# One projection for queries and one for keys in the last attention, with the parts on DVE, GpSimd and the first batches moved

## The chip, the cores and the metric

The kernel runs on one core of one Trainium2 chip. The metric is the device time of one execution in microseconds. Engines: PE is TensorE, DVE is VectorE, ACT is ScalarE, POOL is GpSimd, SP is SyncE, which here only issues DMAs.

## The reference, cut to what matters

The reference is two layers, each of a mixer and a feed-forward gate. The change lies in the attention of the second layer and in the feed-forward part ("experts", a soft mixture with slots) that runs ahead of it. For 16 batches of 512 positions and 128 channels, 16 heads of 8:

```python
def apply_rope(x, rope):
    x1, x2 = (x[..., ::2], x[..., 1::2])
    cos = rope[..., ::2]
    sin = rope[..., 1::2]
    return jnp.concatenate([x1 * cos - x2 * sin, x1 * sin + x2 * cos], axis=-1)
q = apply_rope(proj(Wq, bq), rope)
k = apply_rope(proj(Wk, bk), rope)
v = apply_rope(proj(Wv, bv), rope)
scores = jnp.einsum('bhqd,bhkd->bhqk', q, k) / math.sqrt(hd)
probs = jax.nn.softmax(scores, axis=-1)
out = jnp.einsum('bhqk,bhkd->bhqd', probs, v)
out = apply_rope(out, -rope)
out = out.transpose(0, 2, 1, 3).reshape(B, N, DIM)
return out @ Wo.T + bo
```

The result is multiplied by silu of the experts' output and added to the residue.

## The kernel before, in words

Each engine has a program of its own, in which the order of its work is written out by hand; semaphores tie them together. The kernel runs norm, convolution, two local attentions with their feed-forward parts, then `Experts` (a loop over `b` from -4 to 15, one batch an iteration) and last `Full`, the attention of this case. Work of `Full` that comes early is put into the loop of `Experts` as a "guest" at numbered places (`guest(b, place)`).

**A batch of Full.** Scores are computed twice: once by query rows to find each row's maximum (`maximum(b, u)`, `u` = 0 to 63: 16 heads times 4 query tiles; a bf16 matmul of 75 rows on PE, L1751, and a `tensor_reduce` on DVE, L2000), and once by key rows for the exponentials (`weigh`, PE L1807, and ACT L1934), from which the outputs are summed (`apply`, PE L1817, four column groups at a time). The negated maxima come into the second matmul as three more rows of the queries: they are transposed (`fold`, PE L1800, DVE L2032), split into three bf16 parts on POOL (L1680 to L1686), and ACT issues the DMAs that store them and put them under the queries (`fold_out`, `fold_back`).

**The loop.** Iteration `b` has 64 slots. Each slot does one `weigh` of batch `b` and one `maximum` of batch `b + 1`; every four slots (a half) are closed by an `apply`. Maxima use PSUM banks 0 to 2 in turn, so PE may be three of them ahead of DVE; weighs use banks 3 to 5 (three ahead of ACT), the apply groups bank 7. Everything else shares bank 6, one user after another: PE waits before each until the former content has been read (`bank_six`). These others are, at the slots of before: projections of batch `b + 2` (2, 5, 22, 28), folds (3, 35), values of `b + 1` (36), the transposes for the division of each quarter (10, 26, 42, 58), and of batch `b - 1` the transposes back (`flip_back`, 21) and the output projection (`project`, 23).

**Queries and keys.** For each of `s` = 0 (queries) and 1 (keys) there are two fp32 projections, one of the even and one of the odd channels, each with its channels twice (`WA` holds four matrices). `v_heads` (DVE L1984) adds the bias and multiplies by a table: part `n` = 0 gives (x1 cos, x1 sin), part 1 gives (-x2 sin, x2 cos). POOL adds the two (L1623). The sum is split into three bf16 parts: ACT casts (L1893, at slot 8 or 31), POOL subtracts (L1628), ACT casts (L1898, slot 11 or 34), POOL subtracts (L1634). SP then stores the parts in DRAM in three DMAs (L1568), waits for them, and loads them stacked as 72 rows (`h_qs`, `h_ks`, L1572, 1152 KB). The queries' SP work stands ahead of the store of batch `b - 1` and the two loads of the residue and the gate, the keys' work behind these.

**POOL** in iteration `b`: fold of the second half, parts of the queries of `b + 2`, then the rotation back of batch `b - 1` (`unturn`) and the end of its sum (`project`), parts of the keys, fold, rotation of the values (`g_values`), gate.

**The front.** In experts' iteration 14 the guests project queries, keys and values of batch 0, all through bank 0; in iteration 15 they do 10 maxima of batch 0 (`FIRST = 10`). After the experts the other 54 follow, with the four projections of batch 1 among them; then the loop starts.

## Time and profile before

| what | value |
|---|---|
| median of 3 runs | 2995.86 us (2991.87 to 2996.12) |
| profiled execution, its time | 2995.9 us |
| profiled execution, its span | 2994.1 us |
| PE busy | 2782.8 us (93%) |
| DVE busy | 2246.5 us (75%) |
| ACT busy | 1797.8 us (60%) |
| POOL busy | 1480.0 us (49%) |
| mean granted clock of PE | 0.978 |

The shares are over the whole span; `Full` is its last 930 us or so, and its stages must be read by themselves. Busy time of PE counts pipelined matmuls whose ends are modelled, so it is read beside the distance of their starts.

### The profile page before, as it was taken

Reading aid. Unit: us, or ns where it says so; the run is one execution under the profiler, and the core shown is the slowest. Engines: PE = TensorE matmul, PEld = TensorE weight load, DVE = VectorE, ACT = ScalarE, POOL = GpSimd, SP = SyncE. Lnnn points to the kernel's source line nnn. Section 1 sums busy time; section 2 is a strip of 40 time slices with the busy share of each in tenths; the row PEclk is TensorE's granted clock in tenths of the full one; section 3 lists DMA queues with packets and bytes.
Section 4 is the critical chain, followed back from the end, with each engine's and each line's share of the span. In section 5 each row is a group of like instructions: output and inputs, shape, how many; then the busy total and the mean of one; then the engine's idle time right before and its main releaser. Section 6 shows DMA issues by size and latency. Waiting matters only on the chain.

```text
span 2994.1 us, 55793 instructions
## 1 busy us (share of the span) xinstructions
PE 2782.8 (93%) x20844; PEld 1509.8 (50%) x20844; DVE 2246.5 (75%) x4504; ACT 1797.8 (60%) x4753; POOL 1480.0 (49%) x1899
## 2 busy tenths in 40 slices
PE   5889999997987999998997999998999999999997
PEld 4745666664434666665443665664233333333332
DVE  6568899874778899885567666655888888888882
ACT  4237677664325677675334666652577777767776
POOL 5059898983339998995231111112244344344332
PEclk9999999999999999999998999999899999999999
DMA  6611111111001111111001101103433334243230
...
DMA packets 165821, 173.55 MB, mean 58 GB/s; under 512 B 22123, under 2 KB 153365, under 8 KB 161045
## 3 DMA queue, kind: packets, MB, share of 16 engines
...
q14 instruction: 105, 0.86, 0.1%
...
## 4 chain that ended last, share of the span: by engine, by line
PE 78%; DVE 8%; ACT 7%; issue 4%; POOL 3%; DMA 1%; POOLq 0%; SPq 0%; DVEq 0%; ACTq 0%
PE ps L1817 8%; PE ps L1807 8%; PE ps L104 7%; PE ps L1751 7%; PE ps L579 6%; PE ps L630 4%; PE ps L616 4%; PE ps L648 4%; PE ps L608 3%; PE ps L594 3%; PE ps L917 3%; PE ps L907 3%; PE ps L926 3%; PE ps L1150 2%; ACT l_pm L681 2%
## 5 line engine op out<-in xcount | busy, mean ns | idle before, releaser
L2000 DVE TENSOR_REDUCE h_mx<-ps 128x1 f32<-128x512 f32 x1024 | 647.9, 682 | 87.6 <-PE ps L1751 87.1
L1934 ACT ACTIVATE h_pt<-ps 128x512 f32<-128x512 f32 x1024 | 548.9, 601 | 203.3 <-PE ps L1807 201.8
L681 ACT ACTIVATE l_pm<-ps,l_nmx 128x128 f32<-128x128 f32 x1024 | 360.6, 379 | 204.9 <-DVE l_nmx L780 204.9
L1751 PE MATMUL ps<-h_ks,h_qs 75*128 75x512 bf16 x1024 | 396.0, 389 | 11.2 <-DVE h_mx L2000 5.2
L1807 PE MATMUL ps<-h_qs,h_ks 75*128 75x512 bf16 x1024 | 386.8, 383 | 2.9 <-ACT h_pt L1934 2.6
L555 POOL TENSOR_TENSOR l_t<-l_t 128x1024 f32<-128x1024 f32 x128 | 303.8, 2373 | 143.7 <-DVE l_t L745 143.7
L519 POOL TENSOR_TENSOR l_pm<-l_pm,l_rc 128x1024 f32<-128x1024 f32 x128 | 243.1, 1899 | 116.9 <-DVE l_rc L797 115.5
L1817 PE MATMUL ps<-h_pt,h_va 128*32 128x512 f32 x2048 | 272.4, 604 | 0.0
L579 PE MATMUL ps<-l_wq,R 128*128 128x512 f32 x512 | 244.6, 600 | 18.9 <-DVE l_t L745 17.0
L548 POOL TENSOR_TENSOR l_t<-l_t,l_inv 128x1024 f32<-128x1024 f32 x128 | 243.8, 1905 | 0.0
L1807 PEld LDWEIGHTS ps<-h_qs,h_ks 75*128 75x128 bf16 x1024 | 98.5, 97 | 283.2 <-ACT h_pt L1934 182.1
L671 ACT ACTIVATE l_sq<-ps 128x512 f32<-128x512 f32 x256 | 153.1, 600 | 130.2 <-DVE l_t L745 81.6
L681 ACT ACTIVATION_READ_ACCUMULATOR l_pm<-ps,l_nmx 128x1 f32 x1024 | 222.7, 217 | 0.0
L737 DVE TENSOR_TENSOR l_t<-ps,l_tc 128x512 f32<-128x512 f32 x256 | 171.1, 668 | 49.2 <-PE ps L579 47.6
L1130 POOL TENSOR_TENSOR e_eb<-e_eb,e_rb 128x2048 f32<-128x2048 f32 x16 | 57.6, 3602 | 274.6 <-DVE e_rb L1440 274.6
L780 DVE TENSOR_REDUCE l_nmx<-ps 128x4 f32<-128x512 f32 x256 | 164.0, 682 | 36.2 <-PE ps L630 33.7
L745 DVE TENSOR_TENSOR l_t<-ps,l_ts 128x512 f32<-128x512 f32 x256 | 174.2, 681 | 2.2 <-POOL l_t L555 1.4
L1751 PEld LDWEIGHTS ps<-h_ks,h_qs 75*128 75x128 bf16 x1024 | 100.6, 98 | 140.6 <-DVE h_mx L2000 64.6
L579 PEld LDWEIGHTS ps<-l_wq,R 128*128 128x128 f32 x512 | 96.8, 193 | 147.5 <-issue 121.7
L608 PEld LDWEIGHTS ps<-ident_s,l_pm 128*128 128x128 f32 x1024 | 119.0, 141 | 101.2 <-issue 69.0
L608 PE MATMUL ps<-ident_s,l_pm 128*128 128x128 f32 x1024 | 138.4, 275 | 30.5 <-ACT l_vt L693 23.1
L104 PE MATMUL ps<-ident_s,l_t 128*128 128x128 f32 x1024 | 142.8, 283 | 21.1 <-POOL l_t L548 20.9
...
## 6 DMA issues: line engine op xcount, KB each, us to landing
...
```

The costliest lines, as they stand in the source:

```text
L104: ins_ = pe.e.transpose(out[:, 128 * c:128 * c + 128], ins(c), ident)
L519: g.e.tensor_tensor(self.PM[:, k], self.PM[:, k], bc(self.rc[:, k, :], (2, 128)), ALU.mult).then_inc(s["scaled"], 1)
L548: g.e.tensor_tensor(t, t, bc(self.inv[:, b % 2, 16 * c:16 * c + 16], (2, 64)), ALU.mult).then_inc(s["unit"], 1)
L555: g.e.tensor_tensor(t, t, self.T2[:, u % 2, :], ALU.add).then_inc(s["mixed"], 1)
L579: ins = pe.e.matmul(self.k.ps[:, bank + h, :], self.R[:, b, c * 128:c * 128 + 128], self.WQ[:, h * 512:h * 512 + 512], start=True, stop=True)
L608: ins = pe.e.transpose(ps[:, 6 + half, 128 * w_:128 * w_ + 128], self.PM[:, k, 4 * half + w_, :], self.ident)
L681: ins = a.e.activation(self.PM[:, k, w8, :], ps[:, 4 + half, 128 * (w8 % 4):128 * (w8 % 4) + 128], ACT.Exp, bias=self.nmx[:, k, w8:w8 + 1] ...
L1751: pe.e.matmul(self.k.ps[:, at % 3, :], self.QS[k][:, h, 128 * qt:128 * qt + 128], self.KS[k][:, h, :], start=True, stop=True).then_inc(sel ...
L1807: pe.e.matmul(ps[:, 3 + at % 3, :], KS[k][:, h, 128 * kt:128 * kt + 128], QS[k][:, h, :], start=True, stop=True).then_inc(self.weighed, 1)
L1817: ins = pe.e.matmul(ps[32 * j:32 * j + 32, 7, :], self.VA[:, k, at:at + 32], self.PT[:, key % 2, j, n, :], start=(kt == 0), stop=(kt == 3) ...
L1934: a.e.activation(self.PT[:, key % 2, j, n, :], ps[:, 3 + at % 3, :], ACT.Exp, scale=1.0 / math.sqrt(8.0)).then_inc(self.exp, 1)
L2000: v.e.tensor_reduce(self.mx[:, b % 2, u:u + 1], self.k.ps[:, at % 3, :], AX, ALU.max, negate=True).then_inc(self.maxed, 1)
```

## The change

`WA` now holds two matrices, one for the queries and one for the keys, with the x1 channels in rows 0 to 63 and the x2 channels in rows 64 to 127. One projection gives both. DVE makes three instructions of it: part 0, all 128 rows times (cos, cos); parts 1 and 2, 64 rows each, times (sin, -sin), written to the other half of the rows. POOL adds as before. In the loop the two projections stand at slots 13 and 28, their parts on DVE at 13, 15, 17 and 28, 30, 33; ACT's casts move from 8, 11 to 20, 24 and from 31, 34 to 37, 41; fold, values and one division move from 35, 36, 42 to 38, 40, 44, and the maxima's DMAs with them. POOL rotates batch `b - 1` back before the queries' parts. In the front batch 0 is projected in iteration 13; 28 maxima of batch 0 and the projections of batch 1 (through bank 3) are guests of iteration 15, spread over more and new places; batch 1's parts are stored before the end of the experts, and loaded behind it.

```diff
@@ Experts.tensor: guests at more places
+            guest(b, 2)
             if ahead:
                 look(b + 1, "B", 2)
             if here:
                 across(b, "A", 0)
+            guest(b, 3)
...
                 up(b, 0)
+                guest(b, 4)
                 across(b, "A", 1)
+                guest(b, 5)
                 up(b, 1)
-            guest(b, 2)
+            guest(b, 6)
...
@@ Full
-    FIRST = 10
+    FIRST = 28
...
+    def sp_out(self, sp, b, s):
...
+            sp.wait_ge(self.rested, 2 * b + s + 1)
+            sp.wait_ge(self.qk_back[k], self.qk_base[k] + 48 * (b // 3))
+            for n in range(3):
...
+    def sp_back(self, sp, b, s):
...
+            sp.wait_ge(self.qk_out[s], 48 * (b + 1))
+            sp.wait_ge(self.weighed, 64 * (b - 2))
...
     def early_sync(self, sp):
...
+            if b == 13:
+                self.sp_parts(sp, 0, 0)
             if b == 14:
-                self.sp_parts(sp, 0, 0)
+                self.sp_parts(sp, 0, 1)
             if b == 15:
-                self.sp_parts(sp, 0, 1)
+                self.sp_out(sp, 1, 0)
...
     def sync(self, sp):
+        self.sp_out(sp, 1, 1)
         self.experts.over(sp)
+        self.sp_back(sp, 1, 0)
+        self.sp_back(sp, 1, 1)
+        self.sp_constants(sp, 1)
+        self.sp_constants(sp, 2)
...
@@ Full.gpsimd
         for b in range(NB + 1):
             fold(b, 1)
+            if b:
+                unturn(b - 1)
             self.g_heads(g, b + 2, 0)
             self.g_first(g, b + 2, 0)
             self.g_others(g, b + 2, 0)
             if b:
-                unturn(b - 1)
                 project(b - 1)
...
@@ Full.pe_heads, early_tensor
-            pe.e.matmul(self.k.ps[:, bank, :], self.WA[:, 2 * s + n, :], self.XT2[:, b, :],
+            pe.e.matmul(self.k.ps[:, bank, :], self.WA[:, s, :], self.XT2[:, b, :],
                         start=True, stop=True).then_inc(self.hm, 1)
...
+        heads = {0: 0, 6: 1}
+        maxima = {1: (0, 4), 2: (4, 6), 3: (6, 8), 4: (8, 10), 5: (10, 12), 6: (12, 14), 7: (14, 16), 8: (16, 18),
+                  9: (18, 20), 10: (20, 22), 11: (22, 28)}
+        following = {1: 0, 9: 1}
...
@@ Full.tensor, the loop
-                if slot == 2:
-                    heads(b + 2, 0, 0)
                 if slot == 3:
                     fold(b, 1)
-                if slot == 5:
-                    heads(b + 2, 0, 1)
                 if slot == 10 and b:
                     divide(b - 1, 3)
+                if slot == 13:
+                    heads(b + 2, 0)
                 if slot == 21 and b:
                     flip_back(b - 1)
-                if slot == 22:
-                    heads(b + 2, 1, 0)
                 if slot == 23 and b:
                     project(b - 1)
                 if slot == 26:
                     divide(b, 0)
                 if slot == 28:
-                    heads(b + 2, 1, 1)
-                if slot == 35:
+                    heads(b + 2, 1)
+                if slot == 38:
                     fold(b + 1, 0)
-                if slot == 36:
+                if slot == 40:
                     values(b + 1)
-                if slot == 42:
+                if slot == 44:
                     divide(b, 1)
@@ Full.scalar, the loop
-                if slot == 9:
+                if slot == 10:
                     fold_out(b, 1)
-                if slot == 16:
+                if slot == 18:
                     fold_back(b, 1)
-                if slot == 41:
+                if slot == 45:
                     fold_out(b + 1, 0)
-                if slot == 48:
+                if slot == 54:
                     fold_back(b + 1, 0)
-                if slot == 8:
+                if slot == 20:
                     first_part(b + 2, 0)
-                if slot == 11:
+                if slot == 24:
                     other_parts(b + 2, 0)
...
-                if slot == 31:
+                if slot == 37:
                     first_part(b + 2, 1)
-                if slot == 34:
+                if slot == 41:
                     other_parts(b + 2, 1)
@@ Full.v_heads, early_vector
         if b < NB:
-            v.wait_ge(self.hm, 4 * b + 2 * s + n + 1)
-            v.wait_ge(self.rested, 2 * b + s)
-            v.e.scalar_tensor_tensor(self.rot[:, n, :], self.k.ps[:, bank, :], self.cb[:, 2 * s + n:2 * s + n + 1],
-                                     self.RC[:, n, :], ALU.add, ALU.mult).then_inc(self.rotated, 1)
+            v.wait_ge(self.hm, 2 * b + s + 1)
+            if n == 0:
+                v.wait_ge(self.rested, 2 * b + s)
+                v.e.scalar_tensor_tensor(self.rot[:, 0, :], self.k.ps[:, bank, :], self.cb[:, s:s + 1],
+                                         self.RC[:, 0, :], ALU.add, ALU.mult)
+            else:
+                r, to = HALVES[n - 1][0], HALVES[2 - n][0]
+                ins = v.e.scalar_tensor_tensor(self.rot[to, 1, :], self.k.ps[r, bank, :], self.cb[r, s:s + 1],
+                                               self.RC[r, 1, :], ALU.add, ALU.mult)
+                if n == 2:
+                    ins.then_inc(self.rotated, 1)
...
+        heads = {0: 0, 1: 1, 5: 2, 6: 3}
+        maxima = {1: (0, 4), 2: (4, 6), 3: (6, 10), 4: (10, 14), 5: (14, 16), 6: (16, 22), 7: (22, 28)}
+        following = {1: 0, 3: 1, 6: 2, 7: 3}
...
@@ Full.vector, the loop
+                if slot in (13, 15, 17):
+                    heads(b + 2, 0, (13, 15, 17).index(slot))
...
+                if slot in (28, 30, 33):
+                    heads(b + 2, 1, (28, 30, 33).index(slot))
```

## Rows read from the trace of the kernel before

**Rows 1.** Busy time by stretch, attention's loop: us, each engine's busy us, clock, DMA share, GB/s.

```profile
2170.00:2500.00 330.00, 323.62 (x1811) 115.06 (x1811) 277.47 (x480) 233.69 (x444) 135.07 (x180) 1.00 0.37 104
```

**Rows 2.** Timeline of ACT: the copy at slot 21, three iterations.

```profile
2793.10 0.59 ACT L1966 COPY h_oe<-ps 128x512 f32<-128x512 f32 x1
...
2848.18 0.59 ACT L1966 COPY h_oe<-ps 128x512 f32<-128x512 f32 x1
...
2900.91 0.59 ACT L1966 COPY h_oe<-ps 128x512 f32<-128x512 f32 x1
```

**Rows 3.** Timeline of PE, one iteration: apply groups, one projection and the weigh behind.

```profile
2405.38 1.07 PE L1817 MATMUL ps<-h_pt,h_va 128*32 128x512 f32 x8
...
2411.59 1.06 PE L1817 MATMUL ps<-h_pt,h_va 128*32 128x512 f32 x8
...
2414.86 1.07 PE L1817 MATMUL ps<-h_pt,h_va 128*32 128x512 f32 x8
...
2418.75 1.06 PE L1817 MATMUL ps<-h_pt,h_va 128*32 128x512 f32 x8
...
2440.58 1.07 PE L1817 MATMUL ps<-h_pt,h_va 128*32 128x512 f32 x8
...
2443.41 1.07 PE L1817 MATMUL ps<-h_pt,h_va 128*32 128x512 f32 x8
...
2445.28 1.02 PE L1736 MATMUL ps<-R,h_wa 128*128 128x512 f32 x2
2446.14 0.38 PE L1807 MATMUL ps<-h_qs,h_ks 75*128 75x512 bf16 x1
```

**Rows 4.** Timeline of PE, slots 20 to 23 of iteration 14, which projects nothing.

```profile
2898.83 1.06 PE L1817 MATMUL ps<-h_pt,h_va 128*32 128x512 f32 x8
...
2900.27 0.60 PE L104 MATMUL ps<-ident_s,h_or 128*128 128x128 f32 x4
...
2901.58 1.13 PE L1837 MATMUL ps<-h_wo,h_oe 128*128 128x128 f32 x8
...
2903.07 1.06 PE L1817 MATMUL ps<-h_pt,h_va 128*32 128x512 f32 x8
```

**Rows 5.** Timeline of DVE: maxima of batch 0 after the experts.

```profile
2099.04 16.81 DVE L2000 TENSOR_REDUCE h_mx<-ps 128x1 f32<-128x512 f32 x28
```

**Rows 6.** Timeline of DVE in the last feed-forward part: full and half tiles.

```profile
1586.60 1.40 DVE L1044 SCALAR_TENSOR_TENSOR f_hh<-ps,f_b,f_gg 128x512 f32<-128x512 f32 x2
...
1589.19 1.51 DVE L1049 SCALAR_TENSOR_TENSOR R<-ps,f_b,R 64x512 f32<-64x512 f32 x2
```

**Rows 7.** Timeline of POOL and SP: last parts of the keys, store and load.

```profile
2421.84 1.16 POOL L1634 TENSOR_TENSOR h_part<-h_rot,h_part 128x512 bf16<-128x512 f32 x1 [0.84 <-ACT h_part L1898]
...
2423.03 1.60 SPq L1568 DMA_DIRECT2D qk_scratch<-h_part  x3
...
2427.89 0.31 SPq L1572 DMA_DIRECT2D h_ks<-qk_scratch  x1
```

**Rows 8.** Busy time by stretch, a microsecond behind that load: the DMA share.

```profile
2435.00:2436.00 1.00, 1.00 (x11) 0.29 (x4) 0.78 (x2) 0.24 (x2) 0.00 (x0) 1.00 0.13 33
```

**Rows 9.** Timeline of SP and PE in the front: key load and two stands.

```profile
2057.18 0.32 SPq L1572 DMA_DIRECT2D h_ks<-qk_scratch  x1
...
2065.90 0.95 PE L1751 MATMUL ps<-h_ks,h_qs 75*128 75x512 bf16 x3 [3.96 <-issue]
...
2116.82 0.61 PE L1751 MATMUL ps<-h_ks,h_qs 75*128 75x512 bf16 x1 [1.67 <-DMA h_ks<-qk_scratch]
```

**Rows 10.** Timeline of ACT: first copies of iterations 13, 14 and 15.

```profile
1994.08 1.08 ACT L1294 COPY e_ebt<-ps 128x512 f32<-128x512 f32 x2
...
2019.92 1.08 ACT L1294 COPY e_ebt<-ps 128x512 f32<-128x512 f32 x2
...
2050.92 1.07 ACT L1294 COPY e_ebt<-ps 128x512 f32<-128x512 f32 x2 [2.17 <-PE ps L104]
```

**Rows 11.** Busy time by stretch, iteration 15 (third number with a bracket: DVE).

```profile
2050.00:2080.00 30.00, 24.09 (x130) 16.45 (x130) 12.32 (x26) 5.82 (x9) 1.30 (x2) 0.94 0.31 88
```

174 lines of the change are left out of this document (84 added, 90 removed).

## The prediction

> **What bounds the kernel now.** I read first the busy time by stretch: in the attention's loop PE is busy 98% of the time, DVE 84%, ACT 71%, POOL 41%, at full clock [rows 1]. PE sets the pace there, with DVE close behind. Then the timeline: the loop has a fixed period. The copy of the turned-back output (slot 21) comes every 55.08 us; into the last one, where only the projections of slots 2 and 5 are missing, it is 52.73 [rows 2]. Then PE alone, by the apply groups that close each half of four slots: a plain half takes 2.83 us, a lone projection makes it 3.89, so 1.06 more [rows 3], of which 0.86 is PE's own time (from the projection to the next weigh) [rows 3]. The half of slots 20 to 23, which holds flip-back, projection and output projection, takes 6.21 us [rows 3], and without a projection 4.24 [rows 4]. So the four projections of a batch cost 2.35 (slots 2, 5) + 1.97 (slot 22) + 1.06 (slot 28) = 5.4 us, of which 3.4 is PE's work and 2.0 are waits on bank 6. Without any the period would be 49.7.
>
> DVE needs 0.60 us a maximum (28 in 16.81) [rows 5], so 2.4 in a plain half of 2.83: it has 0.4 to spare in each, and with three banks it can be about three maxima late before PE stops.
>
> Last the front. PE stands 3.96 us in iteration 15 until batch 0's keys are back, and 1.67 us at the first maximum of batch 1 for its keys [rows 9]. Between them the maxima of batch 0 run alone at DVE's pace, 0.60 each [rows 5].
>
> **The loop, part by part.** Iterations 0 to 13 hold projections: 14 times what follows. *Removed:* two of four projections, and the one squeezed between flip-back and output projection. *Added on DVE:* three instructions for a projection pair, one full and two of 64 lanes. Elsewhere two such half-tile instructions take 1.51 us, two full ones of the same kind 1.40 [rows 6]: half the lanes save nothing, and the usual overlap of 0.1 with the neighbour is missing. So a full one costs 0.65, a half 0.75, and I add 0.08 for the maximum behind each half: 2.3 us a group, 4.6 a batch, against 4 x 0.65 = 2.6 before. DVE goes from 0.84 x 55.1 = 46.3 us a batch to 48.3.
>
> This is where the Trainium skill speaks against the change: "VectorE: DVE Perf Modes", section "Two Vector instructions with no wait between them", has an instruction start only when all before it have finished if it starts on another group of 32 partitions than the last one did. By it the half-tile instructions and the maxima behind them would all be held. The pair above agrees (1.51 against 1.40); without the rule a group would cost 2.0.
>
> *Queries (slots 13, 15, 17).* I replay the order by hand, t = 0 when the result of maximum 12 is there. DVE: maximum 12 to 0.6; it waits for the projection until 0.85; first part to 1.5; 13 and 14 to 2.8; second part to 3.6; 15 and 16 to 4.9; third part to 5.6. PE runs as far ahead as three banks allow and loses under 0.1; DVE has caught up in the half of slots 20 to 23, where PE has two extra pieces. So 0.86 + 0.07 = 0.95. But ACT: POOL adds from 5.7 to about 6.9; ACT's first part (slot 20) waits for that, with the OE copy (slot 21) queued behind it, and PE's output projection (slot 23) behind that. First part to 7.5, exponential to 8.0, copy, output projection near 8.7, where it would start at 7.7 (1.3 after flip-back [rows 4]). That is 1.0 of new waiting: 1.9 in all. Bounds: 0.95 if ACT is on time, 2.3 if POOL is also late.
>
> *Keys (slots 28, 30, 33).* The same replay: all five parts of the chain find DVE without a half that has spare PE work. Third part ends at 6.4 from the half's start, maximum 34 waits for 31, 35 for 32, 37 for 34, 38 for 35; the start of slot 40 is 1.7 late (0.86 of it PE's). Bounds: 0.86 and 2.3 (all of DVE's time as PE's).
>
> *Moved:* fold and values to 38, 40, their copies and the quarter's division to 44, 45, 54: each meets the same half as before with nothing beside it, nothing gained or lost; POOL's fold ends near slot 45, where ACT issues it, cover about 0. The rotation back (four products and two sums on POOL) now goes first: it starts when slot 10's division is done, and by my reading its six short instructions are over near slot 17, before the add is wanted and some 3 us before flip-back; behind it on POOL stand only the adds of slots 17 to 24. SP's parts leave some 7 slots later, so the output store and both loads of the residue follow the query load, near slot 36, for ACT's tanh at slot 46: about 1 us of cover.
>
> Period: 49.7 + 1.9 + 1.7 = 53.3; I take 53.1, as some of ACT's wait may fall into PE's own. Gain 2.0 x 14 = 28 us. Ends: 49.7 + 0.95 + 0.86 = 51.5 (50 us) and 49.7 + 4.6 = 54.3 (11 us).
>
> **The cover of the key load.** ACT's last part moves from slot 34 to 41. From there: a cast, 0.6 like the copy of [rows 2], and POOL's last subtraction until the store is issued, 1.2 [rows 7], parts out until the key load is issued 4.9 [rows 7], load 7.3 to 8 (the DMA engines fall quiet in 2435 to 2436 [rows 8]), 8.7 as in iteration 15 [rows 9], and 1.6 until ACT reaches the slot: 15.6 to 17.0. From the same point PE needs, out of the 24.7 us of halves 8 to 15 [rows 3], some 19 until the next batch's first maximum. Cover 2 to 3 us, where it was 7 or more.
>
> **The front.** Iterations 13 and 14 took 25.84 and 31.00 us [rows 10]; the second held four projections and the values, 5.2 us. Now 13 gets two and the values (about 3.2) and 14 none: 2 us gained. Iteration 15: the stand of 3.96 goes, since the keys come an iteration sooner. In its place come 18 more maxima (10.8 us of DVE) and both groups of batch 1 (4.6). DVE was busy 12.3 of 30 us there [rows 11]; it would be 27.7. That fits only if packed without holes, and experts' copies now stand behind maxima on DVE, so I take 3 us of overrun (0 to 6). Behind it 18 maxima and four parts fewer, 10.8 + 2.6 = 13.4, and the 1.67 wait for keys mostly gone: batch 1's keys are issued near 42 us after iteration 15's start, the loop starts near 54. Net 12, with the first 2: 14 (9 to 18).
>
> **Sum.** The profiled execution took 2995.9 us, the median of the runs shown is the same. 2995.9 - 28 - 14 = 2954.
>
> **The rivals.**
> *A, the loop is freer (0.22):* ACT is not late, DVE hides more of its parts: period 51.5 to 52.4. For it: PE is the bound, POOL idles 59%. Against it: the replay of ACT at slot 20. 2995.9 - 14 - 45 = 2937.
> *B, DVE or a transfer takes most of it back (0.20):* 48.3 us of DVE in 53 is 91%, and the half after an apply always starts with a short wait of DVE; or the residue's loads come late for tanh, with exponentials queued behind it. Period 54 to 54.7, and the front gives 9: 2995.9 - 9 - 11 = 2976.
> *C, slower (0.05):* the key load lands late. PE stops at the next batch's first maximum, DVE and soon ACT behind it, each time. The place is the load of 1152 KB; it decides when it takes some 14 us (its cover of 2 to 3, plus the 2.0 gained, plus the front's 1.0 a batch, over 8), as if two loads ran one after another. Against it: the DMA engines were quiet about 8 us after the load was issued [rows 7, 8]. At 1 us beyond: 2995.9 + 14 = 3010.
> *D, the front does nothing (0.05):* holes in iteration 15 eat what its maxima bring, the loop as forecast: 2966.
> *E:* the forecast as it stands, 0.48.
>
> **How the numbers follow.** 2954 is E's; its own range is 2944 to 2966. For 8 in 10 the range takes in D, most of A and B: 2931 to 2978. A measurement of this kernel tells about 0.2% (6 us) from no change. Faster by more: A, D, E and nearly all of B, 0.92; within it 0.03 (the edge of B and C); slower 0.05.
>
> **What would show it.** The OE copies of slot 21 some 53.1 us apart (51.5: A; over 54: B). The half of slots 20 to 23 near 5.2 us with PE's output projection waiting on ACT, and ACT's first part waiting on POOL's add. The half-tile instructions at 0.75 us each. No stand of PE for keys in iteration 15; DVE busy over 85% of it, the iteration 30 to 34 us long. No DMA wait at a batch's first maximum; if there is one each time, the cover was misjudged. The prediction fails most likely by the replay of DVE and ACT, each tenth of a microsecond in a batch being 1.4 us of the time, or by holes in iteration 15.

## The result and the profile after

The kernel before took 2994.0 us in the runs beside it (median of 4, 2991.9 to 2996.1), the changed kernel 2975.4 us (median of 4, 2972.1 to 2978.9): ratio 0.9937, 95% interval 0.9925 to 0.9950. Forecast was 2954. The gain is 18.6 us where 42 was forecast; the value lies inside the range of 2931 to 2978, near its upper end.

The profiled execution took 2973.4 us with a span of 2971.6, 22.5 less than before. Part of that is not the change's: iteration 13's first copy, up to which both kernels run the same code, stands at 1989.60 after and 1994.08 before. In all 18 later profiles, whatever the kernel, this copy stood near 1990 or near 1995, so 4.5 us of the difference come from ahead of the change. From that copy to the end the profile went from 1000.0 us (2994.1 - 1994.08) to 982.0: 18.0 us. This distance is the second measure in the tables below.

The loop first, in the timeline of ACT, the copy at slot 21 as in [rows 2].

```profile
2395.20 0.58 ACT L2000 COPY h_oe<-ps 128x512 f32<-128x512 f32 x1
...
2448.83 0.58 ACT L2000 COPY h_oe<-ps 128x512 f32<-128x512 f32 x1
...
2824.87 0.58 ACT L2000 COPY h_oe<-ps 128x512 f32<-128x512 f32 x1
...
2878.07 0.58 ACT L2000 COPY h_oe<-ps 128x512 f32<-128x512 f32 x1
```

The period is 53.63 us in most batches where it was 55.09, and 53.71 in the mean of twelve; a few are 53.9 or 54.1. Forecast was 53.1. The last period with projections in it is 53.20, where [rows 2] have 52.73. One without the queries' group would be 51.66 (53.63 less the 1.97 found below); the other 1.5 us are a stand of ACT, 1.5 long, at the tanh for the gate's load, behind which PE's half of slots 48 to 51 took 4.28 us instead of 2.83. From the first of these copies to the end the loop gave 15.8 us (806.99 to 791.20).

Where a period's time goes, in the timeline of PE (the counterpart of [rows 3]):

```profile
2389.19 1.07 PE L1860 MATMUL ps<-h_pt,h_va 128*32 128x512 f32 x8
...
2392.40 1.07 PE L1860 MATMUL ps<-h_pt,h_va 128*32 128x512 f32 x8
...
2393.84 0.60 PE L104 MATMUL ps<-ident_s,h_or 128*128 128x128 f32 x4
...
2395.84 1.16 PE L1880 MATMUL ps<-h_wo,h_oe 128*128 128x128 f32 x8 [0.53 <-ACT h_oe L2000]
...
2397.36 1.07 PE L1860 MATMUL ps<-h_pt,h_va 128*32 128x512 f32 x8
...
2400.68 1.07 PE L1860 MATMUL ps<-h_pt,h_va 128*32 128x512 f32 x8
...
2404.57 1.06 PE L1860 MATMUL ps<-h_pt,h_va 128*32 128x512 f32 x8
...
2407.84 1.06 PE L1860 MATMUL ps<-h_pt,h_va 128*32 128x512 f32 x8
```

The reader subtracts neighbours. The half that ends at 2389.19 holds the queries' projection and took 3.70 (0.87 over the plain 2.83), the next 3.21 (0.38 over), the half of slots 20 to 23 took 4.96 where [rows 4] have 4.24 (0.72 over): 1.97 for the queries' group. The keys' two halves took 3.89 and 3.27, 1.06 + 0.44 over; the next one, with a fold in it, 3.30 where a fold's half without keys takes 2.94, 0.37 over: 1.87. Forecast were 1.9 and 1.7.

Why slots 20 to 23 are long, in the timelines of POOL and then ACT:

```profile
2392.89 1.27 POOL L1647 TENSOR_TENSOR h_rot<-h_rot 128x512 f32<-128x512 f32 x1 [3.32 <-DVE h_rot L2024]
```

```profile
2394.19 0.62 ACT L1924 CAST h_part<-h_rot 128x512 bf16<-128x512 f32 x1 [1.47 <-POOL h_rot L1647]
2394.72 0.59 ACT L1969 ACTIVATE h_pt<-ps 128x512 f32<-128x512 f32 x1
2395.20 0.58 ACT L2000 COPY h_oe<-ps 128x512 f32<-128x512 f32 x1
```

ACT stands 1.47 us in slot 20 for POOL's add, the output copy is queued behind it, and PE's output projection waits 0.53 us for the copy. That is the chain the prediction replayed. DVE's half tiles took what it said (0.74 and 0.76), and the stretch of [rows 1] now has DVE at 89% where it had 84%:

```profile
2389.98 0.74 DVE L2024 SCALAR_TENSOR_TENSOR h_rot<-ps,h_cb,h_rc 64x512 f32<-64x512 f32 x1
...
2392.05 0.76 DVE L2024 SCALAR_TENSOR_TENSOR h_rot<-ps,h_cb,h_rc 64x512 f32<-64x512 f32 x1
```

```profile
2170.00:2500.00 330.00, 326.35 (x1830) 112.14 (x1832) 293.24 (x505) 237.91 (x455) 138.08 (x186) 1.00 0.39 104
```

Now the front, first the copies that answer to [rows 10] (ACT), then iteration 15 as in [rows 11].

```profile
1989.60 1.08 ACT L1301 COPY e_ebt<-ps 128x512 f32<-128x512 f32 x2
...
2018.11 1.08 ACT L1301 COPY e_ebt<-ps 128x512 f32<-128x512 f32 x2
...
2043.48 1.07 ACT L1301 COPY e_ebt<-ps 128x512 f32<-128x512 f32 x2 [2.50 <-PE ps L104]
```

```profile
2050.00:2080.00 30.00, 24.66 (x121) 14.98 (x119) 24.19 (x42) 4.13 (x7) 5.34 (x5) 0.89 0.12 40
```

Iterations 13 and 14 took 53.9 us, 3.0 less. DVE is busy 81% in the 30 us shown, where 41% was shown before. They leave out the start of iteration 15, which now begins 6.5 us ahead of them: from its first copy to the end of the experts' last product (2079.27) iteration 15 took 35.8 us, with DVE busy for 27.3 of them, 76%; before it was 29.1 us. PE stood 5.3 us in it for maxima that DVE had not read, and DVE stood for results of PE in turn, 2.3 us at a product of the experts and 2.2 at another: these are holes. From the third copy to DVE's last maximum of batch 0 it was 64.9 us before (2050.92 to 2115.85) and is 57.5 now: 7.4 less. So 10.4 us were in hand at that point. Then PE stood, in the chain of work that ended last and in the timeline of PE:

```profile
2085.95 14.10 DMA mx_scratch<-h_mp
...
2100.07 6.32 DMA h_qs<-mx_scratch
...
2106.52 0.58 PE ps L1850
```

```profile
2106.52 0.58 PE L1850 MATMUL ps<-h_qs,h_ks 75*128 75x512 bf16 x1 [6.68 <-DMA h_qs<-mx_scratch]
```

The 24 KB of batch 0's maxima took 14.1 us to be stored and 6.3 to come back; the median store of the kernel before took 1.4. The timeline of SP shows what lay beside them:

```profile
2084.33 0.97 SPq L1589 DMA_DIRECT2D h_qs<-qk_scratch  x1
2085.34 0.93 SPq L1592 DMA_DIRECT2D h_qs<-in_none  x1
2087.74 0.29 SPq L1589 DMA_DIRECT2D h_ks<-qk_scratch  x1
2088.07 0.62 SPq L1570 DMA_DIRECT2D h_ks<-in_ones  x2
```

Batch 1's two loads of 1152 KB, and constants of batches 1 and 2. The two groups' transfers had been spread over the maxima of batch 0 before, and now all start when those are nearly over. Of the 10.4 us the stand of 6.68 in place of the 1.67 of [rows 9] took 5.0 back; up to the output copy at slot 21 of the loop's iteration 1 (2187.11 before, 2180.40 after) a further 5.0 went, measured against what the loop's shorter period alone gives (1.8 for that stretch). Between experts' iteration 13's first copy and that output copy the whole change brought 2.2 us, 1.8 of them the loop's: the front, forecast at 14, gave 0.4.

### The profile page after: what moved, and what is told of

It reads as the page before. It is cut to its first block, busy times and chain, and to the rows that moved or that the text cites. A ratio compares the mean times of both kernels' runs of the same rounds, so it can differ in the third digit from the quotient of the medians.

```text
span 2971.6 us, 55682 instructions
## 1 busy us (share of the span) xinstructions
PE 2769.3 (93%) x20780; PEld 1496.8 (50%) x20780; DVE 2269.8 (76%) x4536; ACT 1793.5 (60%) x4753; POOL 1476.4 (50%) x1899
## 4 chain that ended last, share of the span: by engine, by line
PE 76%; DVE 7%; ACT 7%; issue 4%; POOL 3%; DMA 2%; SPq 0%; POOLq 0%; DVEq 0%; ACTq 0%
PE ps L1860 8%; PE ps L1850 7%; PE ps L104 7%; PE ps L1780 7%; PE ps L579 7%; PE ps L630 4%; PE ps L648 4%; PE ps L616 4%; PE ps L608 3%; PE ps L594 3%; PE ps L907 3%; PE ps L917 3%; PE ps L926 3%; PE ps L1150 2%; ACT l_pm L681 2%
## 5 line engine op out<-in xcount | busy, mean ns | idle before, releaser
L1850 PE MATMUL ps<-h_qs,h_ks 75*128 75x512 bf16 x1024 | 389.1, 385 | 11.6 <-DMA h_qs<-mx_scratch 6.8
```

The costliest lines, as they stand in the source:

```text
L1850: pe.e.matmul(ps[:, 3 + at % 3, :], KS[k][:, h, 128 * kt:128 * kt + 128], QS[k][:, h, :], start=True, stop=True).then_inc(self.weighed, 1)
```

## The experiments

Times are medians, ratios are to the kernel before in the same session (median there 2992.5 to 2996.4 us) with 95% intervals; the last column goes from iteration 13's first copy to the end of the profiled execution.

| kernel | us | ratio | interval | copy to end |
|---|---|---|---|---|
| before | 2994.0 | 1 | | 1000.0 |
| changed | 2975.4 | 0.9937 | 0.9925 to 0.9950 | 982.0 |
| loop_only | 2982.9 | 0.9956 | 0.9944 to 0.9969 | 984.4 |
| ones_first | 2977.0 | 0.9936 | 0.9923 to 0.9949 | 979.5 |
| keys_held | 2979.8 | 0.9947 | 0.9934 to 0.9959 | 983.5 |
| cast_22 | 2967.4 | 0.9904 | 0.9891 to 0.9917 | 972.5 |
| one_part | 2959.6 | 0.9880 | 0.9864 to 0.9896 | 964.8 |
| adjacent | 2996.6 | 0.9999 | 0.9989 to 1.0010 | 1001.1 |
| early_fold | 2977.4 | 0.9940 | 0.9927 to 0.9953 | 980.2 |
| both | 2965.3 | 0.9900 | 0.9884 to 0.9915 | 973.1 |
| query_first | 2968.9 | 0.9911 | 0.9898 to 0.9925 | 971.8 |
| one_part_22 | 2957.5 | 0.9875 | 0.9859 to 0.9891 | 965.1 |
| keys_late | 3060.1 | 1.0207 | 1.0182 to 1.0231 | 1065.7 |
| wide | 3007.8 | 1.0040 | 1.0025 to 1.0056 | 1002.6 |
| split_load | 2958.3 | 0.9877 | 0.9864 to 0.9890 | 968.1 |
| one_part_tanh | 2949.8 | 0.9846 | 0.9833 to 0.9859 | 953.0 |
| filler | 2977.6 | 0.9943 | 0.9932 to 0.9955 | 983.0 |
| tanh_52 | 2964.3 | 0.9896 | 0.9883 to 0.9909 | 970.5 |
| split_tanh | 2959.9 | 0.9880 | 0.9866 to 0.9893 | 963.3 |
| wide_tanh | 2976.5 | 0.9945 | 0.9932 to 0.9959 | 981.3 |

### Loop and front apart

**loop_only.** The whole front is put back: `FIRST = 10`, batch 0 projected in iteration 14, batch 1's groups among batch 0's maxima, SP's order as before.

```diff
-    FIRST = 28
+    FIRST = 10
...
+            if u == 12:
+                heads(1, 0)
+            if u == 28:
+                heads(1, 1)
```

> The new loop with the old front: batch 0 is projected in iteration 14 again, maxima 0 to 9 alone run in iteration 15, and batch 1's two groups stand among batch 0's maxima at 12 and 28 (one projection each). Theory (the loop gives what its period says, and the front's loss is real): the period of the copy at slot 21 stays 53.6 to 53.7 us, against 55.1 before; over 12 to 14 intervals that is 16.5 to 19 us, and the front gives 1 to 2 more from four projections fewer. So 18 to 21 us under the kernel before, within 3 us of the changed kernel: the front of the change then gave nearly nothing. Rival (the front gave what was forecast, 14 us, and the loop little): only 5 to 9 us under the kernel before, and the changed kernel 10 us or more faster than this one.

It came out 13 us faster than the kernel before by the ratio and 15.6 by the copy to the end, with the same period of 53.63. The changed front is worth 5.7 us more by the ratios, whose intervals overlap, and 2.4 by the profiles. The period is the theory's, the time is neither's: the loop gave less than 18 to 21, as between iteration 13's first copy and the output copy of the loop's iteration 1 this kernel is 1.1 us slower than the one before. The late full clock, below, is of about that size.

**cast_22.** ACT's casts of the queries' parts behind the output copy.

```diff
-                if slot == 20:
+                if slot == 22:
                     first_part(b + 2, 0)
-                if slot == 24:
+                if slot == 25:
                     other_parts(b + 2, 0)
```

> The changed kernel, but ACT casts the queries' first part at slot 22, behind the output copy of slot 21, and the other two at slot 25 (20 and 24 before). Theory (ACT waits in slot 20 for POOL's add, and the copy and PE's output projection stand behind it): the copy starts 0.6 to 1 us sooner after flip-back, the half of slots 20 to 23 falls from 4.96 to 4.2 to 4.5 us, the period from 53.6 to 52.9 to 53.2, and 13 batches make 6 to 10 us faster than the changed kernel. Rival (DVE is the bound in that stretch: 89% busy, three parts just behind it, and PE's projection waits in the end for DVE's order): the period stays 53.5 to 53.7 and the time within 2 us.

The theory's numbers came out: period 52.86 in most batches (53.0 in the mean), and the half of slots 20 to 23 at 4.24, which is what it takes with no projection anywhere near [rows 4]. In the timelines of ACT and PE the copy now goes ahead of the cast, and the output projection waits for nothing:

```profile
2338.64 0.58 ACT L2000 COPY h_oe<-ps 128x512 f32<-128x512 f32 x1
2339.13 0.60 ACT L1969 ACTIVATE h_pt<-ps 128x512 f32<-128x512 f32 x1
2339.61 0.62 ACT L1924 CAST h_part<-h_rot 128x512 bf16<-128x512 f32 x1
```

```profile
2336.56 1.07 PE L1860 MATMUL ps<-h_pt,h_va 128*32 128x512 f32 x8
...
2339.31 1.13 PE L1880 MATMUL ps<-h_wo,h_oe 128*128 128x128 f32 x8
2340.80 1.07 PE L1860 MATMUL ps<-h_pt,h_va 128*32 128x512 f32 x8
```

Two changed slot numbers are worth 9.9 us by the ratios (9.5 by the profiles). All of the 0.72 us was loss; none of it fell into PE's own work.

### What DVE's parts cost

**adjacent.** The three parts in one piece, the spread undone.

```diff
-                if slot in (13, 15, 17):
-                    heads(b + 2, 0, (13, 15, 17).index(slot))
+                if slot == 13:
+                    for n in range(3):
+                        heads(b + 2, 0, n)
```

(and the same at slot 28)

> The changed kernel, but DVE does its three parts of a group one behind the other, at slots 13 and 28, and not at 13, 15, 17 and 28, 30, 33. Theory (three banks of maxima let DVE be about three maxima late): 2.3 us of DVE in one piece stop PE for some 0.5 to 1 us more in each group than the spread parts do, but POOL's add comes 2 us earlier, so ACT's wait at slot 20 and the late copy behind it (about 0.7) go. Together the period is 53.5 to 54.5 us, the time between 2 us faster and 12 us slower than the changed kernel. Rival (DVE's total is all that matters, since it never catches up between the groups): PE loses the same in either order, only ACT's wait goes, the period is 52.8 to 53.1 and the time 8 to 11 us faster.

18.6 us slower than the changed kernel, 7 more than the theory's worst. Its regular period is 54.53, 0.9 over the changed one although ACT's wait is gone, so against cast_22 the spread is worth 1.7 us a batch. Where PE waits is plain in the waits of 2185 to 2500 (total, times, longest):

```profile
PE ps L1780 <- DVE h_mx L2042: 11.9, 11, 1.6
```

One stand per group, 1.1 us in the mean and up to 1.6, which the spread parts don't have. Two periods of this profile were 60.87 and 56.17; in the profile these make up the rest. There the stand took the clock with it. In the timeline of PE, the stand, the apply right behind it and a later one; then the busy time by stretch, whose last number but two is the granted clock:

```profile
2578.41 0.61 PE L1780 MATMUL ps<-h_ks,h_qs 75*128 75x512 bf16 x1 [1.59 <-DVE h_mx L2042]
2578.95 1.94 PE L1860 MATMUL ps<-h_pt,h_va 128*32 128x512 f32 x8
...
2594.71 1.06 PE L1860 MATMUL ps<-h_pt,h_va 128*32 128x512 f32 x8
```

```profile
2568.00:2620.00 52.00, 50.41 (x258) 16.66 (x257) 40.30 (x70) 33.57 (x64) 17.13 (x24) 0.87 0.40 109
```

Everything takes twice as long from the end of the stand until 2592: 13.7 us at 1.2 GHz, which is 6.8 us of work lost, and the period is 6.3 longer than its neighbours. The second long period holds 3.4 us at the lower clock. The other stands of this size passed without it.

**one_part.** DVE makes the second product in one instruction of 128 lanes. The kernel leaves out the swap of the halves, so it is no replacement, only a measure of DVE's cost.

```diff
-            else:
-                r, to = HALVES[n - 1][0], HALVES[2 - n][0]
-                ins = v.e.scalar_tensor_tensor(self.rot[to, 1, :], self.k.ps[r, bank, :], ...
+            if n == 2:
+                v.e.scalar_tensor_tensor(self.rot[:, 1, :], self.k.ps[:, bank, :], ...
```

> The changed kernel, but DVE makes the second product of each projection in one instruction over all 128 lanes (at slots 17 and 33) and not in two of 64 lanes that write the other half of the lanes. It leaves the swap of the halves out, so the sum is that of the unswapped lanes. DVE has 1.0 us less in a group (0.75 + 0.75 + 2 x 0.08 against 0.65), 2.0 less in a batch; PE, ACT and POOL have the same instructions at the same slots. Theory (DVE's load in the halves of the groups is what PE pays beyond its 0.86 a projection): the keys' group falls from 1.87 to about 1.0 and the queries' from 1.97 by 0.5 to 0.9, the period from 53.6 to 51.9 to 52.3 us, 19 to 25 us faster than the changed kernel. Rival (PE waits for something else there, such as bank 6 or ACT, and DVE's order has room): the period stays above 53.2 us, under 6 us faster.

**one_part_22.** With the casts of cast_22 besides.

> The kernel whose second product is one full instruction of DVE (it leaves the swap of the halves out, so the sum is that of the unswapped lanes), and in addition ACT's casts of the queries at slots 22 and 25. Alone, the first edit brought the period from 53.6 to a mean of 52.75, the second to 53.0. Theory (two separate losses, ACT's late copy and DVE's load): they add, period 51.9 to 52.2, 7 to 12 us faster than the kernel with one full instruction alone. Rival (both edits mend the same wait, since a lighter DVE also lets POOL's add and so ACT come sooner): period 52.5 to 52.8, within 3 us.

**one_part_tanh.** And with ACT's tanh at slot 52.

```diff
-                if slot == 46:
+                if slot == 52:
                     a.wait_ge(self.fin_in[b % 2], 32 * (b // 2 + 1))
```

> The kernel with one full instruction for the second product (it leaves the swap of the halves out, so the sum is that of the unswapped lanes) and the casts at 22 and 25, with ACT's tanh at slot 52 in place of 46. With the two edits alone the period stayed at a mean of 52.8, irregular, and ACT waited for the gate's load at the tanh 12 times, 11.2 us in all. Theory (that load is the next bound: DVE's load and ACT's late copy are both gone, but the shorter period and the later stores make tanh late, with the exponentials behind it): the period becomes regular at 51.8 to 52.1, 8 to 12 us faster than without the move. Rival (DVE's half instructions were never worth more than 0.9 a batch): period 52.6 or more, within 3 us.

The first gave 17 us, a little less than its theory, with a period of 52.74 in the mean but irregular (52.2 to 53.5) where 51.9 to 52.3 was expected. The second, which should have added 7 to 12 us, added nothing that the intervals can tell (ratio 0.9875 after 0.9880), period 52.7. Its waits of 2185 to 2810 name why:

```profile
ACT h_f L2008 <- DMA h_g<-g_scratch: 11.2, 12, 1.5
...
PE ps L1850 <- ACT h_pt L1969: 7.5, 11, 1.2
```

In each batch ACT stood at the tanh until the gate's load was there, with the exponentials queued behind it and PE waiting for those. A shorter period meets the same transfer sooner. With the tanh six slots later both waits are gone from the list and the period is 51.9 (mean of twelve 51.89), as in the timeline of ACT of one_part_tanh:

```profile
2335.24 0.58 ACT L2000 COPY h_oe<-ps 128x512 f32<-128x512 f32 x1
...
2386.90 0.58 ACT L2000 COPY h_oe<-ps 128x512 f32<-128x512 f32 x1
```

So the second half tile and the holds, 2.0 us of DVE in a batch, cost 1.0 us of mean period (52.90 in tanh_52, below, to 51.89). By the halves it is 1.2: those of 3.21, 3.27 and 3.30 become 2.83, 2.83 and 2.94, the lengths without any parts of DVE in them, so a group on full instructions costs PE nothing beyond its projection. The difference lies in the halves of slots 0 to 3, mostly 3.0 to 3.4 us instead of 2.94. PE waited there for the next key load three times by up to 0.3 us (2185 to 2810); the rest is not traced.

**tanh_52.** The two slot changes without the full instruction.

> The changed kernel with ACT's casts at slots 22 and 25 and its tanh at slot 52 in place of 46. With the casts alone ACT waited 4 times for the gate's load at the tanh and the period was 52.86 in a batch without such a wait, 53.0 in the mean. Theory (that load's cover is used up): every period is 52.8 to 52.9, 1 to 2.5 us faster than with the casts alone. Rival (the later tanh makes POOL's gate and the next batch's projection late): the period goes above 53.

The first twelve periods are between 52.84 and 53.10, mean 52.90 (cast_22: 53.03); 2 us less than cast_22 from the copy to the end. The timed runs can't tell the two (0.9896 and 0.9904).

**wide**, on top of `both` (below): the queries' parts at 13, 16, 19 and the casts at 24 and 27. **wide_tanh**: the same on top of split_tanh.

```diff
-                if slot in (13, 15, 17):
-                    heads(b + 2, 0, (13, 15, 17).index(slot))
+                if slot in (13, 16, 19):
+                    heads(b + 2, 0, (13, 16, 19).index(slot))
```

> The kernel of both edits, with DVE's three parts of the queries at slots 13, 16 and 19 in place of 13, 15 and 17, and ACT's casts at 24 and 27 in place of 22 and 25. Three parts in one piece cost 0.9 us a batch more than spread by two slots. Theory (the third part then falls into the half of slots 20 to 23, where PE has flip-back and output projection and DVE time to spare): the period goes from 52.9 to 52.6 to 52.8, 1 to 4 us faster than the kernel of both edits. Rival (DVE's backlog is carried into the half of slots 20 to 23 in either case, and the later casts only push SP's stores): the same within 1 us, or 2 to 4 us slower, with the period above 53.

> The same kernel, with DVE's three parts of the queries at slots 13, 16 and 19 and ACT's casts at 24 and 27. At slots 13, 16, 19 without the later tanh the period was 54.5 and more, and ACT waited for the gate's load at the tanh 11 times in 12, 18 us in all, with PE waiting 14.7 us for exponentials. Theory (the whole loss came from that load, which SP issues behind the query load and so two slots later): with the tanh at 52 the period is 52.6 to 52.9, within 3 us of the kernel with parts at 13, 15, 17. Rival (the spread itself costs: the third part at slot 19 holds up flip-back's half): period 53.5 or more, over 8 us slower.

Both theories fell. wide was 42 us slower than `both` (ratio 1.0040 against 0.9900), with periods of 54.5 and some near 57.7. Its waits, 2185 to 2810:

```profile
ACT h_f L2009 <- DMA h_g<-g_scratch: 18.1, 11, 2.9
PE ps L1851 <- ACT h_pt L1970: 14.7, 11, 2.6
```

The later casts push SP's stores and query load, and with them the gate's load that follows in SP's order, past the tanh. Three of the periods (56.67, 57.80, 57.68) hold 3.4 us at the lower clock besides, right behind such a wait. With the tanh at slot 52 that wait is gone, and another takes its place, in the same view of wide_tanh:

```profile
PE ps L1789 <- DMA h_ks<-qk_scratch: 7.0, 8, 3.3
```

Now PE stands for the key load at a batch's first maximum; periods 53.3 to 55.0 and one of 59.95, in which a stand of 3.30 us for this load was followed by 6.8 us at the lower clock. The query load is issued 12.5 us behind the copy of slot 21 where it was 11.0, and the key load, though its own casts did not move, 27.7 in the median where it was 26.3. Some 1.4 us use up the cover of the key load. The rival's numbers came out (19 us slower than split_tanh, nine of twelve periods over 53.5), its cause only in a small part: with the third part at slot 19 the half of slots 20 to 23 is 0.34 longer (2439.49 to 2444.07, 4.58, for 4.24) and the two behind it 0.1 together, some 6 us in thirteen batches.

**keys_late.** The keys' other casts six slots later, the fold's store and load moved behind them.

```diff
-                if slot == 41:
+                if slot == 47:
                     other_parts(b + 2, 1)
-                if slot == 45:
+                if slot == 49:
                     fold_out(b + 1, 0)
-                if slot == 54:
+                if slot == 57:
                     fold_back(b + 1, 0)
```

> The changed kernel, but ACT casts the keys' other parts at slot 47 and not 41, with the fold's store and load moved behind it (49 and 57), so that the key load of 1152 KB is issued some 4.4 us later in each batch. The prediction gave that load a cover of 2 to 3 us. Theory (the cover is that): PE stands 1.4 to 2.4 us at the next batch's first maximum in each of 13 batches, the period is 55.0 to 56.0, and the kernel is 18 to 31 us slower than the changed one. Rival 1 (the load takes less than 8 us or starts sooner than reckoned, so the cover is 5 us or more): no stand, period within 0.3 of 53.6. Rival 2 (it is nearly nothing): stands of 3.5 us and more, over 45 us slower.

It was meant to measure the key load's cover alone and did not. 80 us slower than the changed kernel, period 59.7 in the mean, and the longest new waits of 2185 to 2500 name two things, neither of which is the key load itself:

```profile
ACT h_pt L1969 <- POOL h_mp L1714: 11.0, 5, 2.2
PE ps L1850 <- DMA h_qs<-mx_scratch: 7.4, 5, 2.3
```

The maxima's 24 KB, issued just behind the 1152 KB, came late in each batch (in one followed through, the load issued at 2284.32, 1.7 us behind the key load, took 7.4 us), and ACT stood 2.2 us each time for POOL's fold, which is queued behind the late cast. The clock multiplied these stands: from 2170 on the loop spent 75 us at 1.2 GHz, in every batch, which by half of it is, as an estimate, at most 37 of the 80 us. The run does show in the loop what the front showed once: a small transfer beside a big one takes several times its 1.4 us.

The cover itself can be read from the issue of the key load to the first matmul that reads it: 9.0 to 10.2 us in the changed kernel, mostly 9.9 (14.9 to 16.8 before). Where PE stood for this load, in wide_tanh and one_part_tanh, it had mostly taken 8.6 to 9.0. So the cover is about 1 us, at most 1.6, and not 2 to 3.

### What the front waits for

**ones_first**, **keys_held**: SP's order in the front. keys_held has `sp.wait_ge(self.mx_back[0], 16)` ahead of the last line besides.

```diff
-        self.sp_back(sp, 1, 0)
-        self.sp_back(sp, 1, 1)
         self.sp_constants(sp, 1)
         self.sp_constants(sp, 2)
+        self.sp_back(sp, 1, 0)
+        self.sp_back(sp, 1, 1)
```

> The changed kernel, but SP issues the constants of batch 2's two key and query buffers (24 KB each, on 3 partitions) ahead of the two loads of batch 1, not behind them. It asks which transfers hold back the 24 KB of maxima, whose store took 14.1 us and whose load took 6.3 us in the changed kernel. Theory (the two loads of 1152 KB hold them): nothing changes, the store still takes 13 to 15 us, PE stands 5 to 7 us at the first weigh, time within 2 us of the changed kernel. Rival (the three-partition constants hold them, since each lies on few engines): the load of maxima comes in 2 us instead of 6.3, PE's stand at the first weigh falls to 2 us or less, and the kernel is 3 to 5 us faster than the changed one.

> As the kernel with the constants first, and SP in addition holds batch 1's key load until batch 0's maxima are back (a wait of SP on that load's semaphore); the query load alone stays ahead. Theory (the maxima wait in the DMA engines behind the two big loads): the store takes about 7 us instead of 14.1, the load of maxima 2 or less, PE's stand of 6.68 us at the first weigh goes or falls under 2 us. The key load then starts near 2092 instead of 2088 and lands 8 us later, ahead of the first maximum of batch 1, so no new wait. 3 to 6 us faster than the changed kernel. Rival 1 (the maxima's transfers are slow for another reason, such as their own rows of few bytes at the end of the experts): the stand stays above 5 us and so does the time. Rival 2 (the keys come late instead): a stand of PE at batch 1's first maximum takes the place of the other, time within 2 us of the changed kernel.

Neither gained. With the constants first, PE's stand at the first weigh fell from 6.68 to 1.69, as the rival had it, but the rest came back at the very next matmul, batch 1's first maximum, in the timeline of PE:

```profile
2106.84 0.59 PE L1850 MATMUL ps<-h_qs,h_ks 75*128 75x512 bf16 x1 [1.69 <-DMA h_qs<-mx_scratch]
...
2110.75 0.61 PE L1780 MATMUL ps<-h_ks,h_qs 75*128 75x512 bf16 x1 [3.32 <-DMA h_ks<-qk_scratch]
```

With the key load held until the maxima were back, the maxima took 5.9 and 7.6 us all the same, beside one load of 1152 KB, and PE stood 8.27 for the keys (rival 2, though the kernel was some 3 us slower by the ratios). There, when the query load had landed, the key load took 8.99 us; in ones_first, with the query load under way, 17.30.

**early_fold.** Batch 0's fold ahead of maximum 33; the output projection's weights last. **both** is cast_22 with this.

```diff
-            if u == 36:
+            if u == 33:
                 fold(0, 0)
...
+        sp.wait_ge(self.mx_back[0], 16)
         for dst, src in ((self.WO[:, :], self.late_ins[0]), (self.BO[:, :], self.late_ins[1])):
...
-        v.wait_ge(self.rest_in, 32 + 32)
```

DVE's wait of the last line now stands at its output projection.

> The changed kernel, but batch 0's first fold of maxima stands ahead of maximum 33, not 36, so that its 24 KB are stored some 1.8 us sooner, about when the 1152 KB load of batch 1's queries is issued and not 1.6 us behind it; the output projection's two weight loads are issued once these maxima are back, and DVE waits for them at its first output projection, not ahead of the loop. Theory (the maxima's two transfers wait behind the big loads, and only order matters): the store takes 3 to 8 us instead of 14.1, the maxima are back before DVE's last maximum, PE's stand of 6.68 us at the first weigh goes; what is left is up to 3 us at batch 1's first maximum for the key load. 3 to 6 us faster than the changed kernel. Rival (the key load lands near 2105 in any order, so the stand only moves to batch 1's first maximum): within 2 us of the changed kernel.

> The kernel with ACT's casts at slots 22 and 25 and, with it, the earlier fold and later weight loads of the other run. The two edits touch different stretches, so they should add: 10 us for the casts, as measured, and 3 to 6 for the fold by the theory (0 to 2 by the rival). 2962 to 2965 us at the chip's pace of the first session, 12 to 16 us faster than the changed kernel, and the fastest so far.

**query_first**, on top of `both`: the query load ahead of the keys' stores.

```diff
-        self.sp_out(sp, 1, 1)
         self.experts.over(sp)
         self.sp_back(sp, 1, 0)
+        self.sp_out(sp, 1, 1)
         self.sp_back(sp, 1, 1)
```

> The kernel of both edits (casts at 22 and 25, fold ahead of maximum 33, weight loads last), and SP issues batch 1's 1152 KB query load as soon as the experts' outputs have landed, ahead of the three stores of the keys' parts, not behind them: some 2.8 us sooner. In every run with the new front so far PE's last wait there ended 62 to 63 us after iteration 15's first copy, whichever of three transfers the trace named (maxima, constants, key load). Theory (all that the front still waits for is the total of batch 1's transfers, 3 MB that cannot start before the experts' buffers are free): that wait ends 1.5 to 3 us sooner and the kernel is 1.5 to 3 us faster than the kernel of both edits. Rival (the constants on 3 partitions take their 17 us in any case): their issue does not move, the stand at batch 1's first maximum stays 5 to 6 us, time within 1 us.

In early_fold the store took 3.0 us instead of 14.1 and the first weigh did not stand at all, and the time stayed (ratio 0.9940): the stand moved to batch 1's first maximum, the rival's case.

```profile
2111.43 0.58 PE L1781 MATMUL ps<-h_ks,h_qs 75*128 75x512 bf16 x1 [5.66 <-DMA h_ks<-in_ones]
```

The constants' 24 KB on 3 partitions were issued at 2093.67 and took 17.3 us. `both` equals cast_22 accordingly. query_first did not end the wait sooner either: the query load started 2.8 us earlier, but the keys' stores beside it took 10.6 us instead of 4.3, and the stand was 6.32. Counted from iteration 15's first copy, PE's last wait ended after 63.0 us in the changed kernel, 62.0 in ones_first, 62.5 in early_fold, 62.6 in `both` and 63.2 in query_first: four orders and one place, with whichever of three transfers came last. In keys_held, which holds a load back, it was 65.1. Every DMA of the kernel runs on the same 16 engines, whoever issues it; the Trainium skill says so in "DMA: Bandwidth & Descriptors", section "Issuing engines are not separate DMA queues", and ACT's 24 KB store of 14.1 us beside SP's loads agrees.

**split_load**, on top of `both`: the bytes cut, not the order.

```diff
+            n = 8 if b == 1 else 16
-            sp.e.dma_start(dst[0:72, :, :].rearrange("p h t -> p (h t)"), ...
+            self.load(sp, k, s, 0, n, back)
...
         sp.wait_ge(self.mx_back[0], 16)
+        for s in range(2):
+            self.load(sp, 1, s, 8, 16, self.rest_in)
...
+            if b == 1 and u >= 32:
+                pe.wait_ge(self.rest_in, 32 + 64)
```

> The kernel of both edits (casts at 22 and 25, fold ahead of maximum 33, weight loads last), with batch 1's query and key loads cut in two by heads: heads 0 to 7 (576 KB each), which the first 32 maxima read, as before; heads 8 to 15 only once batch 0's maxima are back. Theory (PE's last wait of the front, 5.7 us at batch 1's first maximum, is the time that 2304 KB take): with half of the bytes the constants and the lower heads land 5 to 7 us sooner, the stand falls under 1.5 us, and the kernel is 4 to 7 us faster than the kernel of both edits. Rival (the constants on 3 partitions take 12 to 17 us whatever lies beside them): the stand stays above 4 us and the time within 1 us.

The theory's case: PE's only listed wait from 2084 to 2172 is 0.2 us, none for maxima, constants or keys, and the kernel is 6.9 us faster than `both` by the ratios, 5.0 from the copy to the end. The first 32 maxima of a batch read 8 of its 16 heads, so half of each load was never urgent. In the timeline of PE the first weigh follows the last maxima of batch 0 at once:

```profile
2098.64 1.80 PE L1789 MATMUL ps<-h_ks,h_qs 75*128 75x512 bf16 x3
2100.23 0.63 PE L1859 MATMUL ps<-h_qs,h_ks 75*128 75x512 bf16 x1
2100.66 0.63 PE L1789 MATMUL ps<-h_ks,h_qs 75*128 75x512 bf16 x1
```

**filler.** PE is kept at work in the stand, all but its last 0.96 us, by matmuls whose result nobody reads.

```diff
         self.experts.over(pe)
+        for i in range(14):
+            pe.e.matmul(ps[:, 7, :], QS[0][:, 15, 0:128], KS[0][:, 15, :], start=True, stop=True)
```

> The changed kernel, and PE runs 14 more matmuls of 75 x 512 into a bank that nobody reads between batch 0's last maximum and its first weigh, where it stood 6.68 us. Nothing else is added or moved. Theory (the stand lengthens the stretch at the lower of TensorE's two clocks, which lasted 12.8 us beyond the first weigh, against 6.5 in the kernel before): full clock comes within 7 us of the first weigh, the half of the queries' group behind the first apply falls from 4.95 to 3.7 us, 1.5 to 3 us faster than the changed kernel. Rival (the low clock comes from something that fillers don't change): the clock rises at the same time, the kernel is the same or up to 1 us slower.

The rival's case. The full clock came 13.0 us behind the first weigh (2112.28), no sooner than without the 14 matmuls (13.2), and in split_load, with no stand at all, after 13.3 (2100.23). The last number but two of such a stretch is the clock; here the stretch in which it rose, of filler and of the kernel before, whose first weigh stands at 2114.52:

```profile
2124.00:2126.00 2.00, 2.00 (x8) 0.69 (x5) 0.39 (x1) 0.60 (x1) 0.00 (x0) 0.68 0.00 0
```

```profile
2120.00:2122.00 2.00, 2.00 (x8) 0.64 (x7) 1.88 (x4) 1.15 (x3) 0.00 (x1) 0.74 0.00 0
```

Before, the full 2.4 GHz were granted 6.5 us behind the first weigh, although PE stood 1.67 us in between. In the thirteen kernels with the new loop in which PE has no stand over 0.3 us behind its first weigh they came 13.0 to 13.5 us behind it, loop_only's 14.2 apart. In the other six PE stands a second time, for batch 1's keys or constants, and they came 18.3 to 23.5 us behind the first weigh, which is 13.2 to 14.6 behind the end of that last stand. So a stand ahead of the first weigh changes nothing, and one behind it puts the full clock off.

Until then a weigh and a maximum follow each other at 0.86 a pair instead of 0.43 or DVE's 0.6. Therefore the first twelve slots took 10.5 us after (2106.52 to 2117.06) and 10.6 before (12.28 with the 1.67 wait taken off), though 2.35 us of projections are gone from them, and the half behind took 4.95 where its like takes 3.70 later: 3.5 us in all. The new loop pays this in every front tried. Why the grant comes later in it was not tested. One difference stands in the rows: the old loop has a pair of f32 projections at slot 2, and the full clock came 3.0 us behind their start; in the new loop the first long piece of f32 work is, a short fold aside, the first apply, 10.5 us behind the weigh where nothing stands in between, and the full clock came 2.4 to 4.5 us behind its start in all nineteen kernels. A run with one f32 projection put back at slot 2 would tell whether that work brings it.

**split_tanh**: split_load with the tanh at slot 52.

> The kernel with casts at 22 and 25, the earlier fold, the late weight loads and batch 1's loads cut in two, with ACT's tanh at slot 52 in place of 46. With the cut loads alone four of its periods were 54.0 to 54.4, in which ACT waited for the gate's load at the tanh, and the mean 53.22. Theory (the edits add): all periods 52.85, 3 to 6 us faster than with the cut loads alone, 2952 to 2956 us, the fastest whole kernel. Rival (the long periods come from other transfers, which only fall on another wait): periods above 53.5 remain, within 2 us.

All but two of its first twelve periods are 52.84 to 52.86, where split_load had three over 54, and from the copy to the end it is 4.8 us shorter. The timed runs put both at one place (0.9880 and 0.9877, intervals 0.0026 wide and more), so the last step is shown in the profile and not in the time. Either is some 36 us under the kernel before and 17 under the changed one.

## Why the prediction was wrong, step by step

- **What bounds the kernel, and the loop's base.** Held. The lone projection's 1.06 and the plain half's 2.83 are found unchanged, and the forecast of 49.7 for a period without projections gives, with the measured 1.97 and 1.87, 53.54 of the 53.63 that most batches took.
- **Queries.** 1.9 forecast, 1.97 measured. The chain of ACT in slot 20 on POOL's add, with copy and output projection behind, is there, but it cost 0.72 and not 1.0; the replay had DVE's parts lose under 0.1 beyond the projection, and they cost 0.38 in the half behind. The two misses cancel, so the close sum is partly luck. POOL's rotation back was over at 2389.6, 3.3 us ahead of the add and over 4 ahead of flip-back, so the move itself cost nothing, as said.
- **Keys.** 1.7 forecast, 1.87 measured, spread over the three halves that the replay named.
- **"Period: 49.7 + 1.9 + 1.7 = 53.3; I take 53.1, as some of ACT's wait may fall into PE's own."** This is the step of the loop that failed, though it is only part of the miss. The replay's own sum was 53.3 and the allowance had no row behind it; cast_22 shows that the whole wait was loss (0.77 a batch). Over 14 batches the allowance is 2.8 us, the two groups' 0.24 above their forecast are 3.4, and 0.09 a batch that no term explains 1.3. Periods longer than 53.63 took 0.9 us in the first twelve and 1.5 in the last, which the sum had at nothing. So the loop, with the 1.8 us of its first stretch, gave 17.6 us instead of 28.
- **DVE's parts.** Priced right, instruction by instruction (0.74 to 0.76 for a half tile, neighbours held). By one_part_tanh 1.0 to 1.2 of the 2.0 us in a batch that half tiles and holds add to DVE reach the period. Spreading the parts is worth 1.7 us a batch (adjacent against cast_22).
- **Cover of the key load, 2 to 3 us; of the residue's loads, about 1 us.** The first was too large: it is about 1 us, by the distances from issue to first use. It sufficed in the changed kernel, where PE never stood for keys in the loop. The second was at its edge: the changed kernel waits for the gate's load three times, 2.1 us in all, 1.5 of them in the last period; two slots later (wide) it is 18 us in eleven batches, and two slots use up the key load's cover too (wide_tanh). Rival B named these late loads and rival C the key load, and neither decided here. B's 2976 is what was measured, but by another road: its front gave 9 and its period 54 to 54.7.
- **Iterations 13 and 14.** 2 us forecast, 3.0 measured.
- **Iteration 15 and the maxima behind it.** 10.4 forecast (13.4 less 3 of overrun), 7.4 measured: the overrun was 6, the upper end of what was given. The iteration took 35.8 us, over the 30 to 34 named as the sign, with DVE busy 76% of it, not over 85%: the holes that the prediction feared. The stand of 3.96 for the keys is gone, as said.
- **"Net 12 ... and the 1.67 wait for keys mostly gone."** This is the step that failed most. The prediction asked only when batch 1's keys are issued (42 us behind iteration 15's start; measured 44.3) against when the loop starts (54; measured 57.5), gave them the 8 us of a lone load, and did not ask what else is under way then. Two loads of 1152 KB, the constants and, at the start, the keys' three stores of 384 KB each share the DMA engines in the very 20 us in which batch 0's maxima must be stored and loaded. The two transfers of 24 KB took 20 us together, PE stood 6.68 instead of 1.67. split_load, which against `both` only puts half of the two loads' bytes off, takes the stand away; four changes of order did not.
- **The clock** was in no sum. It took 3.5 us more than before at the changed kernel's loop start.

Together: 28 + 14 forecast, 17.6 + 0.4 found in the profile, 18.6 in the timed runs. About 10 us are missing in the loop: an allowance that its own replay contradicted, two groups that were each a little dearer, and a few long periods. Nearly 14 are missing in the front: 3 by the overrun, 6.6 by the transfers (the wait of 1.67 was to go and became 6.68), 5 up to the output copy of the loop's iteration 1, of which the clock explains 3.5 and 1.5 stay unexplained, less the 1.0 that iterations 13 and 14 gave beyond their forecast.
